# The end of a triangle layer and the start of a global attention in one program

**Profiler page.** One profiled execution on the slowest core, in us unless ns is written; L12 is line 12 of the kernel. 1 busy time (PEld: TensorE's weight loads), 2 busy tenths in 40 slices (PEclk: granted clock), 3 DMA queues, 4 the chain that ended last, 5 costly groups with the idle time before them and its releaser, 6 DMA issues. The chain is left out here.

```text
span 1716.9 us, 42817 instructions; the slowest of 8 cores (1702.8 to 1716.9 us)
## 1 busy us (share of the span) xinstructions
PE 1588.2 (93%) x17537; PEld 1398.5 (81%) x17537; DVE 1217.8 (71%) x1844; ACT 915.7 (53%) x2119; POOL 706.2 (41%) x307
## 2 busy tenths in 40 slices
PE   7997699999999999974899999999998999999797
PEld 6884478888888888962799999999997879988575
DVE  2337798888888888825778767767754677846686
ACT  4665244555555554534565565565565655545354
POOL 1002698888888888805131011011010223005352
PEclk9999799999999999985899999999999999999899
DMA  3226311111111111005450000000010231236795
GB/s 87 65 68 184 113 34 45 35 45 47 45 35 41 47 45 36 20 25 148 97 207 1 27 27 1 27 27 2 27 32 26 62 91 32 53 96 233 259 290 177
DMA packets 97314, 126.92 MB, mean 74 GB/s; under 512 B 19205, under 2 KB 79383, under 8 KB 97111
## 3 DMA queue, kind: packets, MB, share of 16 engines
q1 hardware_dynamic: 85655, 82.15, 16.5%
q0 software_dynamic: 11456, 41.95, 7.5%
HBM read 80.67 MB, written 43.38 MB: 72 GB/s over the span
## 5 line engine op out<-in xcount | busy, mean ns | idle before, releaser
L824 POOL TENSOR_TENSOR W_pool<-V,v 128x2048 f32<-128x2048 f32 x96 | 488.2, 5139 | 90.3 <-PE psum L557 61.1
L800 DVE TENSOR_TENSOR W<-V,psum 128x2048 f32<-128x2048 f32 x160 | 399.7, 2556 | 6.8 <-ACT v L680 6.5
L1082 PE MATMUL psum<-attention_V_hi,attention_e_hi 128*128 128x258 f32 x1024 | 293.3, 286 | 4.8 <-DVE layer_y L1219 3.9
L1086 PE MATMUL psum<-attention_V_hi,attention_e_lo 128*128 128x258 f32 x1024 | 289.7, 283 | 0.0
L1084 PE MATMUL psum<-attention_V_lo,attention_e_hi 128*128 128x256 f32 x1024 | 288.2, 281 | 0.0
L1262 DVE TENSOR_TENSOR attention_e_lo<-attention_e,attention_e_hi 128x512 fp32r<-128x512 f32 x256 | 186.3, 730 | 106.0 <-ACT attention_e_hi L1152 105.4
L1151 ACT ACTIVATE attention_e<-psum 128x512 f32<-128x512 f32 x256 | 153.0, 598 | 189.4 <-PE psum L1035 188.7
L1082 PEld LDWEIGHTS psum<-attention_V_hi,attention_e_hi 128*128 128x128 f32 x1024 | 194.3, 190 | 15.8 <-issue 6.9
L1084 PEld LDWEIGHTS psum<-attention_V_lo,attention_e_hi 128*128 128x128 f32 x1024 | 194.8, 190 | 9.8
L1086 PEld LDWEIGHTS psum<-attention_V_hi,attention_e_lo 128*128 128x128 f32 x1024 | 194.2, 190 | 0.0
L557 PE MATMUL psum<-W,att 128*32 128x256 f32 x2560 | 180.0, 402 | 5.5 <-DVE W L800 5.5
(11 more groups left out here) (287 smaller groups left out, 3243.2 us busy)
## 6 DMA issues: line engine op xcount, KB each, us to landing
corners_dram<-attention_zeros SPq DMA_DIRECT2D x20, 512.0 KB, 15.9
e_dram<-S SPq DMA_DIRECT2D x16, 512.0 KB, 5.8
att<-e_dram SPq DMA_DIRECT2D x64, 128.0 KB, 2.7
x_in<-in_x_dram SPq DMA_DIRECT2D x32, 128.0 KB, 2.1
x_in<-in_x_dram SPq DMA_DIRECT2D x64, 64.0 KB, 2.3
x_row<-in_x_dram SPq DMA_DIRECT2D x32, 128.0 KB, 2.1
x_dram<-xn SPq DMA_DIRECT2D x32, 128.0 KB, 2.1
h_dram<-h_out SPq DMA_DIRECT2D x32, 128.0 KB, 2.0
```

Source lines behind the costliest of these rows:

```text
L800: nc.vector.tensor_tensor(W[:, w % WS], V2[:, c * LC:(c + 1) * LC, :], psum[:, V1[s % 2], None, a * C:(a + 1) * C].broadcast_to([P, LC, C] ...
L824: nc.gpsimd.tensor_tensor(W_pool[:, w % WP], V2[:, c * LC:(c + 1) * LC, :], v1[:, s % 2, a, None, :].broadcast_to([P, LC, C]), ALU.mult).t ...
L1082: nc.tensor.matmul(psum[:, j, 0:C + 2], e_hi[:, k % RING, part], V_hi[:, k, :], start=first, stop=False)
L1086: m = nc.tensor.matmul(psum[:, j, 0:C + 2], e_lo[:, k % RING, part], V_hi[:, k, :], start=False, stop=final)
```

**Timings so far.**

| | us |
|---|---|
| Time, median of 3 (1714.18 to 1874.39) | 1714.34 |
| The profiled execution's own time | 1718.71 |
| Its span on the slowest core (core 6) | 1716.9 |
| Spans of the 8 cores | 1702.8 to 1716.9 |
| PE busy in it | 1588.2 (93%) |
| DVE busy | 1217.8 (71%) |
| ACT busy | 915.7 (53%) |
| POOL busy | 706.2 (41%) |

**Computes.**

```python
# layer 0
out = jnp.einsum('bijlh,bijhd,bjlhd->bilhd', att, v1, v2)
attn_out = out.reshape(B, N, N, D) @ Wo
h = layer_norm(x + attn_out, g_agg, be_agg)
h = layer_norm(jax.nn.relu(h @ W1 + b1) @ W2 + b2 + h, g_out, be_out)
# layer 1
f = jnp.einsum('bnc,cd->bnd', xf, kernel_f)      # keys, 32 wide
g = jnp.einsum('bnc,cd->bnd', xf, kernel_g)      # queries, 32 wide
h = jnp.einsum('bnc,cd->bnd', xf, kernel_h)      # values, 256 wide
s = jnp.einsum('bnd,bmd->bnm', g, f)
beta = jax.nn.softmax(s, axis=-1)
o = jnp.einsum('bnm,bmc->bnc', beta, h)
return gamma * o + x
```

**Change tried.** The two programs become one. The attention's instructions are given to the same five engine programs, behind those of the output part, and some of them (`*_lead`) are put among the turns after the last product (turn 0 is the first of them). The buffers of layer 0 are placed at fixed addresses, so that those of the attention can lie where the products' operands were. Keys of the last 4 pairs are copied from PSUM and not through DRAM. The last pair's steps come 4 turns sooner. On TensorE a turn's lead stands ahead of the turn's own steps, on ScalarE and VectorE behind them. Lines that only change their indentation are left out.

```diff
+    def memory_free(self, eng):
+        eng.wait_ge(self.pv_done, self.TURNS)
+        eng.wait_ge(self.o_copied, self.TURNS // 2)
+    def stored(self, eng, pairs):
+        for u in range(2):
+            eng.wait_ge(self.xn_stored[u], 16 * len(range(u, pairs, 2)))
+            eng.wait_ge(self.fgh_stored[u], 32 * len(range(u, pairs, 2)))
...
     def pair_at(turn, after):
+        if turn - after == TURNS + 1 + (PAIRS - 1) * (TURNS // 2) - LAST_SOONER:
+            return PAIRS - 1
         m, rest = divmod(turn - after - TURNS - 1, TURNS // 2)
-            return m if rest == 0 and 0 <= m < PAIRS else None
+        return m if rest == 0 and 0 <= m < PAIRS - 1 else None
...
+    LAST_SOONER = 4
...
             @block.sync
...
+                if turn == MINE:
+                    follow.sync_lead(sp)
+            handover.stored(sp, PAIRS)
+            follow.sync(sp)
...
             @block.tensor
...
+                if turn >= MINE:
+                    follow.tensor_lead(pe, turn - MINE)
...
             @block.scalar
...
                 def fgh_copy(m):
+                if m >= follow.LAST_KEYS:
+                    follow.last_keys(act, m, psum[0:D, UP, 0:P])
+                    wait(act, handover.last_low, m - 2 - follow.LAST_KEYS + 1)
...
+                if turn >= MINE:
+                    follow.scalar_lead(act, turn - MINE)
...
             @block.vector
...
+                if turn >= MINE:
+                    follow.vector_lead(dve, turn - MINE)
+                m = pair_at(turn, COPY)
+                if m is not None and m >= follow.LAST_KEYS:
+                    dve.wait_ge(fgh_copied, 2 * m + 1)
+                    follow.last_keys_low(dve, m, fg_out[0:D, m % 2, :])
...
-    FIRST_BANKS = (0, 1, 2, 3, 6, 7)
+    FIRST_BANKS = (2, 6, 3, 4) if lead else (0, 1, 2, 3, 6, 7)
...
+    LAST_KEYS = HW // P - SUB
+    DIRECT = LAST_KEYS * P
+    LEAD_UNITS = MAXU - SUB
+    LEAD_KEYS = {2: 0, 5: 1, 8: 2, 11: 3}
+    LEAD_AT = {8 + n // 2: range(n, n + 2) for n in range(0, LEAD_UNITS, 2)}
+    LEAD_VALUES = {12 + 2 * p: p for p in range(2 * VL)}
...
+    def sync_lead(sp):
+        lead.memory_free(sp)
+        lead.stored(sp, LAST_KEYS)
+        sync_first(sp)
...
+    def tensor_lead(pe, turn):
+        for n in LEAD_AT.get(turn, ()):
+            if n == 0:
+                pe.wait_ge(q_ready, 1)
+            for sem in (k_hi, k_ready):
+                pe.wait_ge(sem, max_place(n, 0)[1] * BANK // KP + 1)
+            unit_make(pe, n, 0)
...
+        for n in range(LEAD_UNITS if lead else 0, NU):
...
+    def scalar_lead(act, turn):
+        if turn in LEAD_KEYS:
+            c = LEAD_KEYS[turn]
+            act.wait_ge(k_loaded[c], 16)
+            nc.scalar.activation(K[2 * D:3 * D, key_part(c)], k_raw[:, key_part(c)], ACT.Copy).then_inc(k_hi, 1)
+            if c == 0:
+                q_part(act, 0, 0)
+                q_part(act, 0, D)
+        if turn in LEAD_VALUES:
+            v_part(act, LEAD_VALUES[turn])
+    def last_keys(act, m, keys):
+        for at in (0, 2 * D):
+            nc.scalar.activation(K[at:at + D, m * P:(m + 1) * P], keys, ACT.Copy).then_inc(last_hi, 1)
...
+    def vector_lead(dve, turn):
+        if turn == 0:
+            lead.memory_free(dve)
+            set_columns()
+        for n in LEAD_AT.get(turn, ()):
+            unit_use(dve, n, 0)
...
+    def gpsimd(pool):
...
+        def keys(c):
+            at = key_part(c)
+            pool.wait_ge(k_loaded[c], 16)
+            nc.gpsimd.tensor_copy(K[0:D, at], k_raw[:, at])
+            pool.drain()
+            low(K[:, at], k_raw[:, at], D).then_inc(k_ready, 1)
...
+        if lead:
+            lead.memory_free(pool)
...
             load_v(0)
             load_v(1)
+        if lead:
+            keys(0)
+            pool.wait_ge(q_hi, 2)
+            low(Q[:, 0, :], q_raw[:, 0, :], 2 * D).then_inc(q_ready, 1)
+            for c in range(1, K_PARTS):
+                keys(c)
+            ones_rows()
...
-            with nc.cleanup_on_exit():
+            with nc.cleanup_on_exit(), ExitStack() as buffers:
...
+                handover = Handover(chip)
+                steps = attention(nc, chip, buffers, "attention1", range(NT), fg_rows[0:D], fg_rows[D:2 * D], pixels(h), pixels(x1), 1.0,
+                                  gamma, None, None, store_x2, clear_rest, constants, y=y, affine=(g_out, be_out),
+                                  prefetch=constants.load_pairs, lead=handover)
+                triangle_output(nc, chip, x, triangle, wo, w1, b1, w2, b2, g_agg, be_agg, g_out, be_out, (kernel_f, kernel_g),
+                                kernel_h, e_dram, inverse_dram, x1, fg, h, handover, steps)
```

More of the change, by code:

```diff
@@ new lines, in triangle_scores, with piece @@
+    chip.part = "softmax0"
+    shifted, shifted2, raised, summed, psum_summed, e_stored, inverse_stored, kept_loaded = chip.sems(
+        "shifted shifted2 raised summed psum_summed e_stored inverse_stored kept_loaded")
+    CH = 8
+    JN = N // CH
+    POOL_SHIFTS = (5, 7)
+    DVE_SUMS = (2, 5, 7)
+    DVE_SHIFTS = [c for c in range(CH) if c not in POOL_SHIFTS]
+    SUM_AFTER = {4: 2}
+    LAST_SUM = len(DVE_SUMS) + 1
+    ON_PE = [c for c in range(CH) if c not in DVE_SUMS]
+    def piece(c):
+        return S[:, c * JN:(c + 1) * JN, :]
@@ L359, in triangle_output @@
 def triangle_output(nc, chip, x, kept, wo, w1, b1, w2, b2, g_agg, be_agg, g_out, be_out, w_fg, w_h,
-                    e_dram, inverse_dram, xn_dram, fg_dram, h_dram):
+                    e_dram, inverse_dram, xn_dram, fg_dram, h_dram, handover, follow):
     chip.part = "out0"
@@ new lines, in triangle_output @@
+    hn, xn = sb("hn", [P, C]), sb("xn", [P, 2, C])
+    hT, uT, x1T = sb("hT", [P, KC, P]), sb("uT", [P, KF, P]), sb("x1T", [P, KC, P])
+    fg_out, h_out = sb("fg_out", [FG, 2, P]), sb("h_out", [P, 2, C])
+    weights = chip.sem("weights")
+    inverse_loaded = [chip.sem(f"inverse_loaded{u}") for u in range(2)]
+    x_loaded = [chip.sem(f"x_loaded{u}") for u in range(XS)]
+    att_loaded = [chip.sem(f"att_loaded{u}") for u in range(2)]
+    xn_stored, fgh_stored, pv_done, fgh_copied = handover.xn_stored, handover.fgh_stored, handover.pv_done, handover.fgh_copied
@@ new lines, in triangle_output, with dve_turn, pool_turn, pair_at @@
+    NWEIGHTS = 4 + len(w_fg) + 5 + 1
+    def dve_turn(n):
+        return n // ND * TURNS + DVE_TURNS[n % ND]
+    def pool_turn(n):
+        return n // NP_ * TURNS + POOL_TURNS[n % NP_]
+    def pair_at(turn, after):
+        if turn - after == TURNS + 1 + (PAIRS - 1) * (TURNS // 2) - LAST_SOONER:
+            return PAIRS - 1
+        m, rest = divmod(turn - after - TURNS - 1, TURNS // 2)
+        return m if rest == 0 and 0 <= m < PAIRS - 1 else None
+    def next_at(turn, after):
+        for a in range(2):
+            step, rest = divmod(turn - after - NEXT[a], TURNS)
+            if rest == 0 and 0 <= step < STEPS - 1:
+                return 2 * (step + 1) + a
+        return None
@@ L815, in _ @@
[L815 to L829 removed]
+                        act.wait_ge(inverse_loaded[s % 2], 16 * 4 * (s // 2 + 1))
@@ new lines, in _ @@
+                    for g in range(2):
+                        m_ = nc.scalar.activation(o[:, n % 2, g * C:(g + 1) * C], psum[:, SUMS[n % 2], g * C:(g + 1) * C],
+                                                  ACT.Copy, scale=inverse[:, s, c, g:g + 1])
+                    m_.then_inc(o_copied, 1)
+                if turn % 2 == 0 and 0 < turn <= MINE:
+                    keep(n - 1)
+                if (m := next_at(turn, VALUES + 1)) is not None:
+                    v1_copy(m)
+                for after, work in later:
+                    if (m := pair_at(turn, after)) is not None:
+                        work(m)
@@ new lines, in _, with product @@
+        @block.gpsimd
+        def _(pool):
+            def product(turn):
+                s, z = divmod(turn, TURNS)
+                c, a = divmod(z, 2)
+                w = s * NP_ + POOL_TURNS.index(z)
+                pool.wait_ge(v1_copied, 2 * s + a + 1)
+                if w >= WP:
+                    pool.wait_ge(pv_done, pool_turn(w - WP) + 1)
+                nc.gpsimd.tensor_tensor(W_pool[:, w % WP], V2[:, c * LC:(c + 1) * LC, :],
+                                        v1[:, s % 2, a, None, :].broadcast_to([P, LC, C]), ALU.mult).then_inc(w_pool_done, 1)
+            for turn in range(-POOL_AHEAD, MINE - POOL_AHEAD):
+                if (turn + POOL_AHEAD) % TURNS in POOL_TURNS:
+                    product(turn + POOL_AHEAD)
+            follow.gpsimd(pool)
@@ new lines, in attention @@
+    set_up, first_loaded, cv_ready, last_hi, warmed = chip.sems("set_up first_loaded cv_ready last_hi warmed")
+    K_PARTS = 4
+    KP = HW // K_PARTS
+    LAST_KEYS = HW // P - SUB
[4 more added lines that the diff above has]
+    LEAD_VALUES = {12 + 2 * p: p for p in range(2 * VL)}
+    k_loaded = [chip.sem(f"k_loaded{c}") for c in range(K_PARTS)]
```

(260 more changed lines are left out.)

1727 lines of the change are left out of this document (733 added, 994 removed).

**After the run.** The edit saved 0.9% of the run time.

The kernel after the change takes 1698.64 us (median of 4, 1698.35 to 1700.0). Its ratio to the kernel before is 0.991, with a 95% interval of 0.9887 to 0.9934: 15.7 us less (1714.34 to 1698.64 us), real and within 2%. The 8 spans of the profiled execution are 1687.0 to 1698.2 us, against 1702.8 to 1716.9 before; its own time is 1700.0 us.

What follows compares the result with a forecast made beforehand. No engine was taken as the limit where the change acts, but a chain of small steps and the new program's start, 86 us. The terms -34 - 5 + 12 = -27 gave about 1687 us, range 1672 to 1702.

Steps and rivals of the forecast that it cites:

- 46 us become 12: From the last pair's end to the first sum over values: 46 us shrink to an estimated 12, a gain of 34.
- The last pair four turns sooner: In the last pairs' steps after the last pick of products: starting the last pair 4 turns sooner gains some 5 us.
- The tail grows by 12 us: In the last pairs' steps: waits for queries and GpSimd's pieces, plus 19 us of reductions on VectorE, cost 12 us.
- The strongest rival: Last pick to first sum: reductions fit VectorE's idle time, tail doesn't grow, some 37 us remain, 1677 us; chance 0.27.

**Why the forecast of 1687 us was off.**

The change made the kernel faster by 15.7 us (1714.3 to 1698.6 us, ratio 0.991); 27 us were forecast. The direction was right, and 1698.6 us lies inside the stated range of 1672 to 1702 us; the gain was little over half of the forecast.

**The main cause.** The merged program takes out what stood between the two layers: from the last pair's end to the first sum over values 43.4 us passed before and 15.6 after (medians of the cores), 27.8 us less. It gives back 11.7 us of that in the last pairs' steps: from the last pick of products to the last pair's end they take 51.6 us and not 39.9. The most of these 11.7 us are one stall. GpSimd issues two 1 MB loads of V at 744 us, copies the first keys, and then a drain keeps it until 755.88 us, 8.7 us idle; TensorE has to pass its first unit of maxima, waits 11.2 us for GpSimd's queries, and all steps queue up behind it. With the loads left on GpSimd and a semaphore in the drain's place, the idle time fell to 0.09 us, the last pair ended 7.2 us sooner (44.4 us) and the kernel took 1692.3 us. With those two loads issued by SyncE and the drain kept, the idle time fell to 0.15 us, the last pair ended 9.7 us sooner (41.9 us) and the kernel took 1689.1 us; there GpSimd is also spared 2.05 us of issuing. It takes both, the drain and loads of GpSimd's own, to make the stall. So the drain waits for transfers which its own engine issued: on all 8 cores of the kernel after the next instruction started 0.24 or 0.25 us after the second load had landed (755.64 us on the slowest core).

The steps of the forecast, one by one:

- *What remains behind the last pair is 12 us, so 46 us become 12.* The mechanism holds, the size doesn't: 15.6 us. Two waits are in it that I hadn't counted. The last quarter of V can be loaded only when the last pair is stored, and ScalarE stands 8.0 us before its first exponential for it; beside that, an operation of VectorE in the maxima's chain takes 5.3 us and not 0.17, while GpSimd works. With ScalarE's copies of that quarter put later 14.1 us were measured, and with GpSimd's subtractions also made to wait for the maxima's chain 9.8.
- *The last pair four turns sooner gives 5 us.* It gives 8.2: with the last pair's steps where they were before, the stretch from the last pick to the first sum took 75.0 us against 66.8 and the kernel 1706.6 us. I priced a turn by the old tail, 41 us for 27 turns, or 1.5 us; in the merged kernel the 4 turns cost 2 us each. What makes them dearer I didn't test.
- *The tail grows by 12 us, for waits on GpSimd and 19 us of reductions together.* This is the step that failed. Measured net of the 7.9 us that the last pair's shift saved before its end, the growth is 11.7 + 7.9 = 19.6 us, and 7.2 of it is the drain's wait, for which the forecast had no term. No row before could show it: there, GpSimd had issued the same loads and then had only a memset and waits for semaphores ahead of it. Without the drain's wait the growth is 12.4 us (9.9 with the loads on SyncE), if the shift is worth 7.9 us there too; so the forecast's 12 fits a kernel that has no such wait. I took GpSimd's work at 1.2 us or more a piece (the first keys alone took 1.06 and 2.33 us) and didn't ask what its drain would wait for.
- *The strongest rival: the reductions fit into VectorE's idle time, 37 us remain.* Without the stall they nearly do: with 28 reductions among the steps and the loads on SyncE the last pair ended 41.9 us after the last pick, with none among them 39.9 (there the drain is kept, but none of the last pairs' steps waits behind it), so they cost some 2 us there. With the stall, the early maxima were worth only 0.8 us: with all 32 behind the last pair the first sum came 67.6 us after the last pick, against 66.8. With the stall gone the stretch is 57.7 us, so that the early maxima should be worth up to 10 us; that is worked out, since early and late maxima weren't both run without the stall.

Together: the growth was 7.6 us larger than forecast (19.6 against 12); the saving behind the last pair was 6.2 smaller (27.8 against 34: 3.6 for the remainder, and 2.6 since the 46 us were those of one slow core and the median is 43.4); the shift of the last pair gave 2.9 more. 27 - 7.6 - 6.2 + 2.9 = 16.1 us, where the stretch became 16.8 us shorter (medians don't add up exactly) and the time 15.7. The larger gain of the shift was not foreseen; it hid part of the two misses.

The small operation on VectorE is beside GpSimd's work in both kernels. The Trainium skill, page "SBUF — State Buffer", section "SBUF: two separate sides", says that GpSimd and a VectorE operation in a two-port mode, or with two inputs in SBUF, share one pair of ports under an exclusive lock: whichever starts first holds it for its whole instruction, and the other is fully blocked. The traces agree that VectorE waits for GpSimd; in which mode the operation ran they don't show. In the kernel before (core 0) it took 0.81 us and ended at 813.40 us, when the first of two subtractions in a row ended on GpSimd (813.38). In the kernel after it was held through more than one instruction: through GpSimd's issue of a transfer and four subtractions in a row (793.33 to 798.66 us, beside 793.13 to 798.62). Why VectorE got in between two subtractions there and not here stays open.

**What to carry to other kernels.**

When work is moved among other work, ask of each engine's every wait what it will wait for in the new place, not only how long the work takes: an in-order engine that pauses in the middle of other steps stops all that is queued behind it. Keep drains of GpSimd away from transfers that it has issued itself; use a semaphore of the instruction in question, or issue the transfers from another engine. And undo the parts of a combined change one by one: of the 16.8 us that the stretch became shorter, 8.2 go when the last pair's steps are put back by 4 turns, and only 0.8 when the 28 early maxima are put behind the last pair, as long as the stall is there.

**What the runs showed of the hardware.**

- A drain on GpSimd behind two loads of 1 MB that GpSimd issued left it idle for 6.9 to 9.3 us on the 8 cores, until 0.24 or 0.25 us after the second load had landed; the drains behind the next copies, with no load of its own under way, left 0.14 us. With the loads issued by SyncE and still under way, the drain left 0.15 us. A wait for the copy's semaphore in its place let the next instruction start in 0.09 us.
- An operation of VectorE on 128x4 numbers, 0.17 us when GpSimd was idle (on all 8 cores with the maxima behind the last pair), took up to 1.05 us beside a single subtraction of GpSimd in the kernel before, 5.2 to 5.3 us on all 8 cores beside four GpSimd subtractions, and 0.55 us beside GpSimd's issue of a transfer alone: it ended at 796.42 us, the issue at 796.44.
- Two waits of 8.0 and 5.3 us side by side: removing the longer gave 1.5 us, and removing the shorter as well gave 4.3 us more.
